# Perceiver layer: probabilities transposed two tiles ahead, with four homes for the split tiles

**Trace summary.** How to read it: one execution, slowest core, us unless ns; L and a number is a source line. 1 busy time by engine, 2 the same in 40 slices (tenths; PEclk the granted TensorE clock), 3 DMA queues, 4 the chain that set the end, 5 groups by cost and what they waited for, 6 DMA issues and landing times.

```text
span 925.8 us, 14753 instructions
## 1 busy us (share of the span) xinstructions
PE 851.2 (92%) x5170; PEld 746.9 (81%) x5170; DVE 582.1 (63%) x1323; ACT 451.7 (49%) x672; POOL 306.2 (33%) x185
## 2 busy tenths in 40 slices
PE   5889999999999999999999999999999996878865
PEld 2869898988898899889988998899889876666763
DVE  5457655766576657664756485658565676666653
ACT  3444554545354535453545363536363455556633
POOL 3442425232523252335233524352333142112100
PEclk9999999999999999999999999999999999989977
DMA  7131313132222222222222222222222150000000
GB/s 235 37 97 46 97 52 92 50 93 63 79 61 80 72 69 69 72 81 61 81 61 81 61 81 61 81 61 81 62 82 78 48 182 1 2 1 11 12 7 17
DMA packets 51230, 61.53 MB, mean 66 GB/s; under 512 B 2800, under 2 KB 50176, under 8 KB 51200
## 3 DMA queue, kind: packets, MB, share of 16 engines
q1 hardware_dynamic: 51200, 61.13, 21.6%
HBM read 60.07 MB, written 1.05 MB: 66 GB/s over the span
## 4 chain that ended last, share of the span: by engine, by line
PE 78%; DVE 11%; issue 6%; ACT 4%; POOL 0%; DMA 0%; DVEq 0%; ACTq 0%; POOLq 0%
PE low L1168 30%; PE high L1193 27%; PE low L1179 8%; PE high L1204 2%; DVE pt_lo L786 2%; PE high L1347 2%; ACT prob L547 1%; PE high L1149 1%; DVE prob L780 1%; PE low L1292 1%; PE high L1258 1%; DVE nmax_a L971 1%; PE low L1375 1%; PE low L1320 1%; PE high L1407 1%
## 5 line engine op out<-in xcount | busy, mean ns | idle before, releaser
L564 ACT ACTIVATE pt_hi<-low 128x512 fp32r<-128x512 f32 (+1 forms) x208 | 124.4, 598 | 354.2 <-PE low L1179 354.2
L766 DVE TENSOR_SCALAR_CACHE_REDUCE prob<-low 128x402 f32<-128x402 f32 (+1 forms) x256 | 146.0, 575 | 142.5 <-PE low L1168 142.1
L418 POOL TENSOR_TENSOR cn_lo<-raw_n,cn_hi 128x1024 fp32r<-128x1024 f32 x64 | 132.1, 2065 | 270.3 <-ACT cn_hi L543 270.3
L786 DVE TENSOR_TENSOR pt_lo<-low,pt_hi 128x512 fp32r<-128x512 f32 (+1 forms) x208 | 143.0, 688 | 114.7 <-ACT pt_hi L564 114.6
L1193 PE MATMUL high<-pt_hi,cn_hi 128*128 128x512 f32 (+1 forms) x416 | 182.9, 440 | 18.3 <-DVE pt_lo L786 18.0
L411 POOL TENSOR_TENSOR ct_lo<-raw_t,ct_hi 128x804 fp32r<-128x804 f32 x64 | 112.7, 1773 | 178.0 <-ACT ct_hi L535 177.6
L1193 PE MATMUL high<-pt_lo,cn_hi 128*128 128x512 f32 (+1 forms) x416 | 164.5, 395 | 0.0
L1193 PE MATMUL high<-pt_hi,cn_lo 128*128 128x512 f32 (+1 forms) x416 | 164.2, 395 | 0.0
L1168 PE MATMUL low<-ct_hi,qp_hi 128*128 128x402 f32 (+1 forms) x512 | 135.4, 346 | 1.6 <-DVE qp_lo L810 1.6
L1168 PE MATMUL low<-ct_lo,qp_hi 128*128 128x402 f32 (+1 forms) x512 | 135.4, 346 | 0.0
L1168 PE MATMUL low<-ct_hi,qp_lo 128*128 128x402 f32 (+1 forms) x512 | 135.2, 345 | 0.0
(11 more groups left out here) (173 smaller groups left out, 934.2 us busy)
## 6 DMA issues: line engine op xcount, KB each, us to landing
raw_n<-in_ctx_nat SPq DMA_DIRECT2D x48, 512.0 KB, 3.8
raw_t<-in_ctx_t SPq DMA_DIRECT2D x48, 402.0 KB, 3.2
raw_t<-in_ctx_t SPq DMA_DIRECT2D x16, 395.0 KB, 3.6
raw_n<-in_ctx_nat SPq DMA_DIRECT2D x16, 65.0 KB
xs<-in_x SPq DMA_DIRECT2D x2, 512.0 KB, 4.0
prob<-in_w_gate SPq DMA_DIRECT2D x1, 1024.0 KB, 5.9
prob<-in_w_up SPq DMA_DIRECT2D x1, 1024.0 KB, 8.1
prob<-in_w_down SPq DMA_DIRECT2D x1, 1024.0 KB, 10.8
```

What stands on the lines that cost most here:

```text
L418: pool.tensor_tensor(cn_lo[0:n, lo:hi, :], raw_n[0:n, g % 2, 0:hi - lo, :], cn_hi[0:n, lo:hi, :].bitcast(F32), ALU.subtract).then_inc(n_lo ...
L564: act.activation(pt_hi[0:n, s, :], turn_ps[s][0:n, :], ACT.Copy).then_inc(pt_hi_ok, 1)
L766: dve.tensor_scalar(prob[:, par, j, lo:hi], score_ps[n % 2][:, 0:hi - lo], SCALE, None, ALU.mult, ALU.max, accum_out=cmax[:, par, j, c:c + ...
L786: dve.tensor_tensor(pt_lo[0:n, s, :], turn_ps[s][0:n, :], pt_hi[0:n, s, :].bitcast(F32), ALU.subtract).then_inc(pt_lo_ok, 1)
```

**Timings so far.**

| what | value |
|---|---|
| time, median of 3 runs | 927.04 us (926.94 to 929.53) |
| the profiled execution, its own time | 927.55 us |
| its span | 925.8 us |
| mean granted TensorE clock, share of full speed | 0.979 |
| TensorE busy (matmuls) | 851.2 us, 92% |
| VectorE busy | 582.1 us, 63% |
| ScalarE busy | 451.7 us, 49% |
| GpSimd busy | 306.2 us, 33% |

**Computes.**

```python
q = (x @ Wq).reshape(b, n, HEADS, DIM_HEAD).transpose(0, 2, 1, 3)
k = (context @ Wk).reshape(b, m, HEADS, DIM_HEAD).transpose(0, 2, 1, 3)
v = (context @ Wv).reshape(b, m, HEADS, DIM_HEAD).transpose(0, 2, 1, 3)
scores = jnp.einsum('bhnd,bhmd->bhnm', q, k) * scale
attn = jax.nn.softmax(scores, axis=-1)
out = jnp.einsum('bhnm,bhmd->bhnd', attn, v)
```

**Patch.** The transposes and both splits of a tile run two tiles ahead of its products (AHEAD = 2) instead of one, across the border of two batches too. The split tiles get four homes in SBUF instead of two, indexed by `home`; the two PSUM banks stay, so a transpose now waits explicitly for the low-part split of the tile two before it. VectorE's multiplication of the last head pair by 1/sum moves from tile 9 to tile 8. The scratch of the dynamic DMA is set to 4096 bytes.

```diff
-        pt_hi = sb("pt_hi", [P, 2, NQ], F32R)
-        pt_lo = sb("pt_lo", [P, 2, NQ], F32R)
+        pt_hi = sb("pt_hi", [P, 4, NQ], F32R)
+        pt_lo = sb("pt_lo", [P, 4, NQ], F32R)
...
+        AHEAD = 2
+
         def slot(par, t):
 
             return (NT * par + t) % 2
+
+        def home(par, t):
+            i = NT * par + t
+            return i % 3 if i < 2 * NT - 8 else (i - (2 * NT - 8)) % 4
...
# ScalarE, split_p
-                act.activation(pt_hi[0:n, s, :], turn_ps[s][0:n, :], ACT.Copy).then_inc(pt_hi_ok, 1)
+                act.activation(pt_hi[0:n, home(par, t), :], turn_ps[s][0:n, :], ACT.Copy).then_inc(pt_hi_ok, 1)
...
# ScalarE, VectorE (split_p) and TensorE (turn), in batch
                 for t in range(NT):
-                    if t < NT - 1:
-                        split_p(b, par, t + 1)
+                    if t < NT - AHEAD:
+                        split_p(b, par, t + AHEAD)
                     elif more_n:
-                        split_p(b + 1, 1 - par, 0)
+                        split_p(b + 1, 1 - par, t + AHEAD - NT)
...
# each engine, ahead of the first batch (TensorE: turn)
             split_p(0, 0, 0)
+            split_p(0, 0, 1)
...
# VectorE
-                dve.tensor_tensor(pt_lo[0:n, s, :], turn_ps[s][0:n, :], pt_hi[0:n, s, :].bitcast(F32),
+                dve.tensor_tensor(pt_lo[0:n, h, :], turn_ps[s][0:n, :], pt_hi[0:n, h, :].bitcast(F32),
...
-                        if t in (5, 6, 7, 9):
-                            normalise(b + 1, 1 - par, min(t - 5, 3))
+                        if t in (5, 6, 7, 8):
+                            normalise(b + 1, 1 - par, t - 5)
...
# TensorE, turn
                 if t == 0:
                     pe.wait_ge(prob_ok, b * NJ + NJ)
+                if not (starts(b) and t < AHEAD):
+                    pe.wait_ge(pt_lo_ok, b * NT + (t - 1))
...
# TensorE, pv
-                        last = pe.matmul(acc_ps[par][k][:, :], c_n[0:n, t, k * P:(k + 1) * P], p_t[0:n, s, :],
+                        last = pe.matmul(acc_ps[par][k][:, :], c_n[0:n, t, k * P:(k + 1) * P], p_t[0:n, h, :],
...
-    nc = bacc.Bacc("TRN2", target_bir_lowering=False, num_devices=1)
+    nc = bacc.Bacc("TRN2", target_bir_lowering=False, num_devices=1, dynamic_dma_scratch_size=4096)
```

More of the change, by code:

```diff
@@ L783, in split_p @@
             def split_p(b, par, t):
-                s, n = slot(par, t), cols(t)
+                s, n, h = slot(par, t), cols(t), home(par, t)
                 dve.wait_ge(pt_hi_ok, b * NT + (t + 1))
-                dve.tensor_tensor(pt_lo[0:n, s, :], turn_ps[s][0:n, :], pt_hi[0:n, s, :].bitcast(F32),
+                dve.tensor_tensor(pt_lo[0:n, h, :], turn_ps[s][0:n, :], pt_hi[0:n, h, :].bitcast(F32),
                                   ALU.subtract).then_inc(pt_lo_ok, 1)
@@ L1183, in pv @@
             def pv(b, par, t):
-                s, n = slot(par, t), cols(t)
+                h, n = home(par, t), cols(t)
                 for g, (lo, hi) in enumerate(GR):
@@ L1212, in batch @@
                 for t in range(NT):
-                    if t < NT - 1:
-                        turn(b, par, t + 1)
+                    if t < NT - AHEAD:
+                        turn(b, par, t + AHEAD)
                     elif more_n:
-                        turn(b + 1, 1 - par, 0)
+                        turn(b + 1, 1 - par, t + AHEAD - NT)
                     if t == 0 and par == 1 and more_n:
@@ L1278, in _ @@
             turn(0, 0, 0)
+            turn(0, 0, 1)
             batch(0, 0, 0, True, False)
```

**Estimate beforehand.** The prediction took TensorE to bound the sixteen batches: 927.0 less 18.0 us of waits and 1.6 us for 16 restarts gives 907.4, said as 908.0 us because a few waits may stay; range 903 to 917.

**After the run.** The kernel now needs 2.4% less time.

The changed kernel takes 905.18 us (median of 4 runs, 904.89 to 905.67) against 926.99 us for the kernel before (4 runs, the three above and one more): 21.8 us less, a ratio of 0.9761 with a 95% interval of 0.9741 to 0.9780. The profiled execution has a span of 903.6 us at a mean granted clock of 0.977.

What follows compares the result with a forecast made beforehand.

Steps and rivals of the forecast that it cites:

- What bounds, and which wait goes: Sixteen batches: TensorE bounds; its one recurrent gap, products waiting for VectorE's split, 18.0 us in 16 waits, goes.
- The sum: Whole kernel: 927.0 less 18.0 us of waits and 1.6 us of restarts gives 907.4, stated as 908.0 us.
- 16 restarts: TensorE after each removed wait: an estimated 0.1 us more saved per restart, 1.6 us in all.
- waits that might stay: TensorE's waits for the split: a few may stay, so 908.0 us was said instead of 907.4.
- The batches with a fold: VectorE's last normalisation, two splits too late, runs 3.21 us during GpSimd's subtraction; the split behind it idles TensorE 1.70 us.
- The batches without a fold: ScalarE's exponential of the last head pair stands ahead of the split TensorE wants next; TensorE idles 0.66 us.
- The extra lead covers both gaps: Tiles transposed two ahead: each split gains a whole step, at least transposes and six products, more than either wait.
- The other side: Transposes behind the wait and the earlier normalisation stop TensorE about 1.5 us in fifteen batches: about 949 or 930; slower, chance 0.05.

Runs made afterwards that it cites:

- the kernel that lost only the seven gaps with a fold: Kernel before, with only ScalarE's copy of the next batch's first four context tiles moved from tile 9 to 10 in batches with a fold: 914.18 us, ratio 0.9865.

**Why the prediction was right.**

The main cause: TensorE, which bounds the cross-attention, stopped about once in every batch for VectorE's low-part split of a probability tile, and the change took those stops away. The rows showed 18.0 us in 16 waits before; after the change no product waits for a split, and one wait of 1.1 us, of a transpose, is left. The time fell by 21.8 us, from 926.99 to 905.18 us; forecast were 908.0 us and a range of 903 to 917.

- **What bounds, and which wait goes.** This held. The stretch of the products lost its 17.0 us of idle time, with nearly the same number of matmuls and the clock at 1.00, and the later stages kept their waits to within about 1 us. One of the sixteen waits, 1.17 us, lay at the first product of the kernel and not, as the prediction had it of all, in the tiles without scores; it stayed, as the wait of a transpose.
- **The sum.** It was 18.0 us of recorded idle plus an estimate of 0.1 us for each of 16 restarts, so 19.6 us, and about half a microsecond was then held back for waits that might stay. The restart was the mis-sized term. From the first transpose to the first product a step without a gap takes 0.36 us and one with a gap of 0.66 us takes 1.26 us: 0.24 us beyond the recorded idle (a gap of 1.70 us takes 2.30 us, again 0.24 beyond). With that, and with the one wait that stayed, the rows give 16.9 + 15 x 0.24 = 20.5 us. From the first transposes to ScalarE's last copy of the cross-attention's sums the trace has 710.96 us before and 690.33 us after, 20.6 us less. The cycle of two batches bears the 0.24 us out: GpSimd's last short subtraction of a batch recurs every 91.48 us before (126.71 to 218.19) and every 88.58 us after (124.05 to 212.63), 2.90 us less, where the two idle entries sum to 2.36 us and, with 0.24 us each, to 2.84 us. So does the kernel that lost only the seven gaps with a fold: 7 x (1.70 + 0.24) = 13.6 us, and between runs at the same mean granted clock of 0.979 that kernel gained 13.8 us (one run of 913.37 against a mean of 927.2 us). These waits do not account for the rest of the 21.8 us: 0.9 us of the difference between the two profiled spans lies ahead of the first transposes, which start anywhere between 54.0 and 55.3 us in the six traces, and what the remainder comes from stays open.
- **The batches with a fold.** The reading was that VectorE's last multiplication by 1/sum comes too late and is stretched to 3.21 us while GpSimd subtracts. It held, and was shown: with only GpSimd's subtraction moved one tile later, the multiplication took 1.05 us, the 1.70 us gap went, and the kernel took 914.18 us (924.94 beside it). In the changed kernel the multiplication starts 1.18 us ahead of GpSimd's instruction, as forecast, and takes 1.05 us.
- **The batches without a fold.** Here the prediction named the wrong instruction. It held ScalarE's exponential to be what delays the wanted split, because it began just before the gap. But in the trace of the kernel before ScalarE makes the high part ahead of the exponential and had it at 412.78; VectorE was in the multiplication of the third head pair until 413.98, and its split came behind that. With GpSimd's subtraction moved as above and that multiplication placed behind the split, the exponential untouched, these gaps went as well and the kernel took 906.62 us. That the forecast for these gaps came true all the same was luck: the extra tile of lead takes them away whichever instruction stands ahead, and with it alone they were gone too.
- **The extra lead covers both gaps.** The prediction credited the lead with more than either wait. For the wait on the split that is so, but by itself the lead was not enough: with two tiles of lead and the multiplication left at tile 9, the kernel took 917.76 us, because the first transpose of the next batch, one tile earlier too, waited 1.6 us for that same multiplication. The move of the multiplication alone gave 916.52 us (924.94 beside both) and left the gaps without a fold. Each part removes one kind of gap, and neither would have reached the result alone.
- **The other side.** The fear was that transposes behind a wait for a split, and a multiplication one tile earlier that waits for the exponential, would stop TensorE by 1.5 us in every batch. In the changed kernel the transposes wait only 1.4 and 1.1 us in all, once each.

The depth was not needed for most of the gain: with one tile of lead, two homes and only the order of two instructions changed, the kernel took 906.62 us against 905.18 us for the changed kernel. What the depth buys here is that the batches without a fold need no reordering. The scratch of the dynamic DMA, set to 4096 bytes in the change, was not tried by itself; the kernel at 906.62 us did without it.

**What to carry to other kernels.**

When a busy engine waits for a short instruction of another, look at what stood ahead of that instruction in its own queue, by the end times, before you deepen the pipeline: moving one long instruction behind the wanted one can give what an extra buffer gives. When you do run further ahead, check every other input of the work that moves, since the wait may follow it, as it did here from the split to the multiplication. And count a gap by the distance between the starts on either side of it, compared with a step that has none, not by the idle time of the row.

**What the runs showed of the hardware.**

VectorE's multiplication of 1601 float32 values, SBUF to SBUF, does not slow down in proportion when GpSimd's subtraction runs; it seems to wait until that ends. The table takes GpSimd's end and the multiplication's end from the timeline of the kernel before; the other multiplications there that start inside one of GpSimd's subtractions also end 0.84 to 0.86 us behind it.

| multiplication starts | takes | GpSimd's end | multiplication's end | behind GpSimd |
|---|---|---|---|---|
| 412.65 | 1.33 | 413.13 | 413.98 | 0.85 |
| 458.70 | 1.79 | 459.64 | 460.49 | 0.85 |
| 463.65 | 3.21 | 466.00 | 466.86 | 0.86 |

Alone it takes 1.05 us. Where the multiplication starts first, GpSimd is the one held up: its subtraction takes 3.10 us instead of 2.38.

```profile
415.70 1.05 DVE L780 TENSOR_SCALAR prob<-prob,rinv 128x1601 f32<-128x1601 f32 x1
415.90 3.10 POOL L418 TENSOR_TENSOR cn_lo<-raw_n,cn_hi 128x1024 fp32r<-128x1024 f32 x1 [2.77 <-ACT cn_hi L543]
```

VectorE's split, which reads PSUM and SBUF, took 0.68 or 0.69 us beside GpSimd too (452.37 in the changed kernel, inside GpSimd's 2.40 us from 451.34). The Trainium skill, page "SBUF — State Buffer", section "Who interferes with whom", says that a VectorE instruction in a two-port mode and GpSimd exclude each other for a whole instruction, and that one with at most one SBUF input outside those modes does not contend. This case's traces agree, with the constant 0.85 us and the constant 0.68 us. Which mode the multiplication ran in, no row shows.
